# Identity products ahead of four waits of TensorE in the linear attention and gating of pairs 0 to 2

**Profiler page.** One profiled execution on the slowest core, in us unless ns is written; L12 is line 12 of the kernel. 1 busy time (PEld: TensorE's weight loads), 2 busy tenths in 40 slices (PEclk: granted clock), 3 DMA queues, 4 the chain that ended last, 5 costly groups with the idle time before them and its releaser, 6 DMA issues. The chain is left out here.

```text
span 1277.7 us, 22878 instructions
## 1 busy us (share of the span) xinstructions
PE 1074.6 (84%) x8418; PEld 770.7 (60%) x8418; DVE 710.4 (56%) x1761; ACT 472.6 (37%) x938; POOL 248.5 (19%) x337
## 2 busy tenths in 40 slices
PE   1227997987899888989988988988989999999990
PEld 1124665544666456766455744773548999999980
DVE  7992444675555666747577655355443444444445
ACT  2111332444365443355533655433003333333332
POOL 3970000010000001201012100002132333333320
PEclk9857998988999899799987998888889999999995
DMA  5123241019521469022806220114921111111105
GB/s 172 18 52 110 84 168 49 18 33 166 68 75 66 195 215 107 31 79 67 165 1 88 88 67 1 33 34 161 375 91 34 43 35 38 39 34 43 35 30 201
DMA packets 73419, 108.88 MB, mean 85 GB/s; under 512 B 16592, under 2 KB 58336, under 8 KB 72864
## 3 DMA queue, kind: packets, MB, share of 16 engines
q1 hardware_dynamic: 66192, 74.75, 23.4%
q0 software_dynamic: 5280, 14.57, 3.5%
q10 hardware_dynamic: 1840, 18.10, 3.5%
HBM read 83.47 MB, written 40.97 MB: 97 GB/s over the span
## 5 line engine op out<-in xcount | busy, mean ns | idle before, releaser
L1721 DVE TENSOR_REDUCE mx<-scores_ps 128x4 f32<-128x1024 f32 (+1 forms) x160 | 186.9, 1168 | 84.3 <-PE scores_ps L1193 44.0
L1549 ACT ACTIVATE pt<-turned_ps 128x1024 f32<-128x1024 f32 (+1 forms) x160 | 157.6, 985 | 146.8 <-PE turned_ps L1189 97.2
L2266 PEld LDWEIGHTS x_ps<-x_xtT,x_w1s 128*128 128x128 f32 x1248 | 145.3, 192 | 3.4 <-ACT x_xtT L2294 1.5
L2266 PE MATMUL x_ps<-x_xtT,x_w1s 128*128 128x128 f32 x1248 | 145.8, 275 | 1.0 <-ACT x_xtT L2294 1.0
L2280 PE MATMUL x_ps<-x_experts,x_hT 128*128 x624 | 141.0, 379 | 0.0
L2280 PEld LDWEIGHTS x_ps<-x_experts,x_hT 128*128 128x128 f32 x624 | 115.6, 190 | 14.2
L2309 ACT ACTIVATE x_hT<-x_ps,x_b1c 128x128 f32<-128x128 f32 x312 | 84.8, 382 | 16.6 <-issue 13.5
L1179 PE MATMUL turned_ps<-q,k 32*128 32x256 f32 x512 | 69.8, 348 | 22.4 <-DVE mx L1721 12.4
L1179 PEld LDWEIGHTS turned_ps<-q,k 32*128 32x128 f32 x512 | 42.3, 198 | 76.1 <-issue 40.6
L1064 POOL COPY vpad<-v 128x32 f32<-128x32 f32 x128 | 22.8, 223 | 311.2 <-PE ps L1230 296.4
L2329 DVE COPY x_w1s<-x_experts 128x2048 f32 x39 | 55.6, 1429 | 49.1 <-PE x_ps L2266 37.5
(11 more groups left out here) (423 smaller groups left out, 1951.4 us busy)
## 6 DMA issues: line engine op xcount, KB each, us to landing
x_slots<-x_slots ACTq DMA_DIRECT2D x4, 4160.0 KB
wexp<-in_L_ffn_w SPq DMA_DIRECT2D x16, 1024.0 KB, 5.4
x_experts<-in_L_ffn_W SPq DMA_DIRECT2D x16, 1024.0 KB, 13.7
q<-heads SPq DMA_DIRECT2D x48, 128.0 KB, 5.0
k<-heads SPq DMA_DIRECT2D x48, 128.0 KB, 10.0
ha<-h SPq DMA_DIRECT2D x16, 256.0 KB, 3.2
x_pair<-y_rows SPq DMA_DIRECT2D x4, 1024.0 KB, 9.3
heads<-nat_k_hi SPq DMA_DIRECT2D x12, 256.0 KB, 3.9
```

The lines of the kernel that those rows point to most:

```text
L1549: sc.activation(pt[v.index // 2 % (PT_RING // 2)][:, :, 0:wide], turned_ps[:, :, 0:wide], ACT.Exp)\
L1721: v.tensor_reduce(mx[:, u.group % 2, 0:blocks, u.n:u.n + 2].rearrange("p b n -> p n b"), scores_ps[:, :, 0:blocks * (P if u.causal else T) ...
L2266: last = mm(ps[2 * (i % 2) + f // KH][:, f % KH * P:(f % KH + 1) * P], w1s[:, i % 2, c, f * P:(f + 1) * P], xtT[:, i % 2, c, :], start=c = ...
```

**Starting point.**

| | before |
|---|---|
| time, median of 3 (lowest to highest) | 1275.31 us (1273.34 to 1276.65) |
| the profiled execution's own time | 1279.39 us |
| its span | 1277.7 us |
| mean granted clock of TensorE | 0.906 |
| TensorE busy (matmul) | 1074.6 us, 84% |
| VectorE busy | 710.4 us, 56% |
| ScalarE busy | 472.6 us, 37% |

**Computes.**

```python
# L1_attn: gated linear attention, 4 heads, dk = 32, dv = 64
q, k, v = (x @ Wq), (x @ Wk), (x @ Wv)             # by heads
gk = log_sigmoid(x @ Wgk1 @ Wgk2 + bgk2) / 16.0
S  = exp(gk_t)[..., None] * S + k_t[..., None] * v_t[..., None, :]   # scan over t
o_t = einsum('bhk,bhkv->bhv', q_t, S) * scale
g = x @ Wg
o = o * rsqrt(mean(o * o, -1) + EPS) * gw * (g * sigmoid(g))
h = layernorm(h + o @ Wo)
# L1_ffn: softmax gate, the two best of 8 experts
gate_scores = softmax(h @ Wg + bg); topk_scores, topk_idx = top_k(gate_scores, 2)
```

**Change tried.** In stage Y1b of pairs 0, 1 and 2, identity products are issued ahead of four waits: two ahead of the transposes of `h2`, one ahead of the scores of heads 0 and 1, two ahead of those of heads 2 and 3, three ahead of the counting of the gate's choices. Each goes into the bank that the work behind the wait uses next, so `take` comes before the wait (ahead of `h2` it is taken there, and again by the transposes).

```diff
             busy_last(p, 5)
+            if p < PAIRS - 1:
+                busy(take("h2_t0", p), 2)
             pe.wait_ge(sg("h2"), p + 1)
             transposes(hb[p % 3], "h2_t", p)
...
                 busy_last(p, h2)
-                banks = [take(f"at{2 * h2}", p), take(f"at{2 * h2 + 1}", p)]
+                first = take(f"at{2 * h2}", p)
+                if p < PAIRS - 1:
+                    busy(first, 1 + h2)
+                banks = [first, take(f"at{2 * h2 + 1}", p)]
...
             busy_last(p, 4)
+            bank = take("gc", p)
+            if p < PAIRS - 1:
+                busy(bank, 3)
             pe.wait_ge(sg("g_both"), p + 1)
-            bank = take("gc", p)
```

**Predicted.** TensorE was taken to bound the middle of the kernel: 15 us of added products less 10 us saved by the clock leave 5 us, counted as 2 us after absorption, giving 1277 us, no change within 0.3%, range 1268 to 1286 us.

**Outcome.** The kernel now needs 0.51% more time.

The change made the kernel slower: 1282.16 us median of seven executions (1279.77 to 1289.42) against 1276.65 us of seven before; the ratio is 1.0051, 95% interval 1.003 to 1.0073, or 6.5 us (3.8 to 9.3). The profiled execution, 1289.42 us with a span of 1287.7 us, is the slowest of the seven (the other spans are 1278.0 to 1283.5), so sums taken from its trace run high.

What follows compares the result with a forecast made beforehand.

Steps and rivals of the forecast that it cites:

- TensorE bounds the middle: Pairs 0 to 2 in the linear attention: TensorE busy eight or nine tenths of almost every slice, so its delays hold all streams.
- a product takes 0.85 us at full clock: Each of the 24 added products: about 0.85 us on TensorE at full clock, 1.7 us at half.
- Products are free ahead of pair 0's transposes, and cost 1.7 us ahead of pair 1's: Transposes of h2: two products fit into 1.91 us of idling at pair 0; pair 1 had no wait, costing 1.7 us.
- The first score banks cost about 1 us: Ahead of the first score banks, pairs 0 to 2: added products cost about 1 us.
- The products ahead of the second score banks end 1.1 us late each, 3.2 us in all: Second score banks: bank free only after the first of two evictions; products end about 1.1 us late, 3.2 over three pairs.
- Three products ahead of pair 0's counts cost 5 us, at half clock: Ahead of pair 0's counts TensorE had no idle time; at about half clock the products cost 5 us.
- Ahead of the counts, 2 us at pair 1 and 2.6 us at pair 2: Products ahead of the counts cost 2 us at pair 1, despite 2.97 us of idling, and 2.6 us at pair 2.
- The clock held up saves 3 us behind pair 0's transposes and 7 us elsewhere: Clock held at full instead of 0.50 after waits: saves 3 us behind pair 0's transposes, 7 us at four other places.
- The net 5 us on TensorE are partly absorbed by later waits for VectorE; I count 2: Additions of 15 us less 10 us saved leave 5 us on TensorE; later VectorE waits absorb part, 2 us counted.

**Where the prediction was right and where it missed.**

The change put 24 identity products of TensorE, which nothing reads, ahead of four waits in the linear attention and gating of each of the pairs 0 to 2. The prediction was 1277 us, no change within 0.3%, range 1268 to 1286. Measured was 1282.16 us, 0.5% slower (0.3 to 0.7%): within the range, but slower where no change was forecast.

The main cause of the loss: 14 of the 24 products stand where TensorE had no idle time that they could fill, and there a product delays the kernel by much or all of its own time. Eight of them, ahead of the counts of pairs 0 and 2 and of pair 1's transposes, came where TensorE had not waited at all; six, ahead of the second score banks, could start only when the wait was over, since it was for the bank that they write, and put those scores off by 4.5 us in all. With 24 products all at three places where TensorE did not wait, the kernel took 1298.42 us, 21.2 us more than before (17.2 to 25.3), as many as the products themselves take in the trace (7.13 + 7.03 + 7.03 us). With six products ahead of the counts of pairs 0 and 2 alone it was 3.6 us slower (0.8 to 6.3), with eleven ahead of the scores and of pair 1's transposes 2.8 us slower (0.1 to 5.5). With 7 products only where TensorE had idled, it was 1.9 and 1.7 us faster than before in two runs, each uncertain by some 3.6 us, so that a gain there is not shown by the times.

Point by point:

- *TensorE bounds the middle; a product takes 0.85 us at full clock.* Held: 0.88 us each in that run of 24.
- *Products are free ahead of pair 0's transposes, and cost 1.7 us ahead of pair 1's.* Held on TensorE: idle time at the first fell from 1.91 to 0.19 us; at the second the two products start 1.7 us ahead of the transposes with no idle time before them. VectorE's work behind pair 1's transposes came only 1.0 us later than before.
- *The first score banks cost about 1 us.* Near: the three products' rows add up to 3.3 us, and 1.8 us of waits went away, which leaves 1.5 us.
- *The products ahead of the second score banks end 1.1 us late each, 3.2 us in all.* Too little: from the first scores to the second it took 6.47 us in place of 3.34 at pair 0, where two products ran 3.60 us at the lower clock, and 0.8 and 0.5 us more than before at pairs 1 and 2: 4.5 us in all, and just so in the run with products ahead of the scores and of pair 1's transposes alone.
- *Three products ahead of pair 0's counts cost 5 us, at half clock.* They took 4.43 us in the trace of the change, but 2.84 us where only the counts of pairs 0 and 2 had products, with the clock full. The half clock read from the trace before does not stand in every execution: the same stretch ahead of the products ran at 0.50 in five of the eight traces at hand (before, the change and six runs with part of the products) and at 1.00 in three. The loss with the six products of pairs 0 and 2 alone was 3.6 us (0.8 to 6.3), against 7.6 predicted.
- *Ahead of the counts, 2 us at pair 1 and 2.6 us at pair 2.* The second held: VectorE's work behind them came 2.6 us later than before in both runs with three products there. The first had the wrong sign: the three products took 2.74 us, at the full clock, lay under the wait of 2.97 us, and the work behind them came 1.3 to 1.4 us earlier in the three traces with them.
- *The clock held up saves 3 us behind pair 0's transposes and 7 us elsewhere.* The clock did hold behind pair 0's transposes: the stretch that ran at 0.50 before ran at 1.00 in each trace with products there, and at 0.50, 0.50 and 0.82 in the three further traces without them. The 3 us were too large: VectorE's work behind began 1.8 us earlier relative to before, and 1.2 to 1.6 us earlier in those three traces without products there. Elsewhere a gain that repeats shows behind pair 1's counts and pair 2's transposes alone, 1.3 to 1.5 us each. TensorE's work was shorter there, but it then waited 0.91 us for VectorE and 0.86 us for ScalarE, where before only the second wait stood.
- *The net 5 us on TensorE are partly absorbed by later waits for VectorE; I count 2.* This is the step that failed: it leaves 2 of the 5 us. With 21.2 us of products where TensorE had not waited, 21.2 us were lost (17.2 to 25.3), so little if anything was absorbed, and the centre of the change's own loss, 6.5 us (3.8 to 9.3), is no smaller than the 5 us that the prediction had before it took off a part.

The books of the profiled execution show on which side the absorbing lies. The products take 26.4 us in it, the sum of their rows at twelve places. TensorE's busy time rises by only 12.6 us, so its other work became 13.8 us shorter. The waits at the places of the change shrank by 10.2 us (1.7 and 2.0 at the transposes of pairs 0 and 2, 1.8 ahead of the first scores, 2.1 ahead of the second, 2.7 at pair 1's counts), yet TensorE's whole idle time fell by only 2.6 us (span less busy time, 203.1 to 200.5): 7.6 us of new waits appeared elsewhere. So in this trace it is what the products give back that is partly absorbed, where the prediction had their cost absorbed. This is one execution and its slowest, set against one of before; no run separated the sizes.

The granted clock from 420 to 880 us was 0.93 after and 0.90 in the same part before (417 to 868 us), which is about 64 and 90 us at the lower of the two levels, 1.2 and 2.4 GHz (twice 0.07 of 460 us, twice 0.10 of 451 us). The Trainium skill, in "TensorE: Matmul & The Clock Gate", section "Terms", takes the penalty of the lower clock as half of the time spent in it; by that rule the 26 us less would be worth an estimated 13 us. The trace agrees for TensorE's own work, 13.8 us shorter, and not for the span, which grew all the same. How much of the 26 us is the products' doing stays open: the two traces of the kernel with products only where TensorE had idled have 0.91 and 0.93 in that part.

**What to carry to other kernels.**

A product that keeps TensorE awake is free only under an idle time that is there at that place in every pass; count the idle time place by place, and where the engine goes straight on, book the product at its own full time. What such a product gives back has to pass the next wait for another engine, so book the gain low: 1.3 to 1.5 us at the two places of this kernel where the traces with and without products lie clearly apart. Where one loop body serves several passes, look at each pass: here the same line waited 2.97 us in one pair and not at all in two others.

**What the runs showed of the hardware.**

The granted clock at one and the same place can differ from one execution to the next, with the same instructions ahead of it: from 520 to 522 us it was 0.50 in the profile before and 1.00 in a run whose first added product came only at 524.65 us. Other places repeat: around pair 1's transposes and around pair 2's counts it was 1.00 in all eight traces. The seven executions of the change have mean granted clocks of 0.903 to 0.945, and their times do not follow them closely: the one of 0.922 took 1279.96 us, the one of 0.918 took 1289.42 us. The Trainium skill, in "TensorE: Matmul & The Clock Gate", section "What's actually happening", says that the number of matmuls run at the lower clock at a kernel's start varies between runs of one kernel. The traces here show such a variation in the middle of a kernel, 0.50 against 1.00, and so the clock at one place of one profile is no safe basis for a term of microseconds.
